# A ninth embedding table picked by one-hot products in a DLRM tower, with raw tables staged in turns and a single buffer for the products

### Which function is being tuned?

```python
e = stack([tbl_f[ids[:, f]] for f in range(26)], axis=1)      # (2048, 26, 128), float32
c = concatenate([dense[:, None, :], e], axis=1)               # 27 features
g = einsum('bfd,bgd->bfg', c, c)[:, IU0, IU1]                 # 351 pairs of each sample
h = concatenate([dense, g, dense], axis=1)                    # (2048, 607)
h = maximum(h @ W_top1 + b_top1, 0)                           # 512
h = maximum(h @ W_top2 + b_top2, 0)                           # 256
y = h @ W_top3                                                # (2048, 1)
```

### What does the change do?

Table 6 moves from the gathered to the picked tables, as a fifth turn of one table with 10 parts; 17 tables are gathered per tile instead of 18, in units of 4, 4, 3, 3 and 3. The tables of turns 0 and 1 are staged in `stage`, those of turn 2 in the last feature slot, and turns 3 and 4 reuse the places of turns 0 and 1 behind their split. The products of one chunk are kept instead of two, so the first batch of a chunk waits until the chunk before has been written. Of the 44 picks of a chunk, 14 lie in the odd slot, between the MLP items, and 30 in the even one. In chunk 0 the one-hots compare with a row number in SBUF instead of a broadcast one in PSUM. Some loads come in another order.

```diff
--- before.py
+++ after.py
@@ -35,7 +35,7 @@
 
 
 
-TURNS = [([8, 9], 8), ([10, 13], 8), ([19, 21], 8), ([0, 1], 10)]
+TURNS = [([8, 9], 8), ([10, 13], 8), ([0, 1], 10), ([19, 21], 8), ([6], 10)]
 PICKED = [f for of_turn, _ in TURNS for f in of_turn]
 PARTS_OF = {f: parts for of_turn, parts in TURNS for f in of_turn}
 GATHERED = [f for f in range(TABLES) if f not in PICKED]
@@ -44,13 +44,16 @@
 PICKS = len(PICK_ITEMS)
 PICK_END = [sum(parts for _, parts in TURNS[:turn + 1]) for turn in range(NT)]
 PART_KINDS = sorted(set(PARTS_OF.values()))
+
+STAGED = (0, 1)
+STAGED_BEHIND = {3: 0, 4: 1}
 PART_AT = {f: sum(PARTS_OF[g] for g in PICKED[:n]) for n, f in enumerate(PICKED)}
 ALL_PARTS = sum(PARTS_OF[f] for f in PICKED)
 RING = 4
 ID_SLOTS = 6
 
 
-UNIT_SIZES = [4, 4, 4, 3, 3]
+UNIT_SIZES = [4, 4, 3, 3, 3]
 NU = len(UNIT_SIZES)
 UNIT_END = [sum(UNIT_SIZES[:u + 1]) for u in range(NU)]
 UNITS = [GATHERED[UNIT_END[u] - UNIT_SIZES[u]:UNIT_END[u]] for u in range(NU)]
@@ -73,7 +76,7 @@
 SPANS = [(c * CHUNK, CHUNK) for c in range(CHUNKS - 1)] + [((TILES - 2 + j) * TILE, TILE) for j in range(2)]
 LAST_Q = len(SPANS) - 2
 SCRATCH_DMAS = 2 * MEMBERS
-ODD_PICKS, SECOND_PICKS = 12, 20
+ODD_PICKS = 14
 L1_ITEMS = [(acc, k) for acc, k in MLP_ITEMS if acc < H1_TILES]
 L2_ITEMS = [(acc, k) for acc, k in MLP_ITEMS if H1_TILES <= acc < ACCS - 1]
 L3_ITEMS = [(acc, k) for acc, k in MLP_ITEMS if acc == ACCS - 1]
@@ -112,12 +115,10 @@
 
     gram = [("gram", t - 1, b) for b in range(GRAM_BATCHES)]
     if t % 2 == 0:
-        first = ODD_PICKS if t > 2 else SECOND_PICKS
-        picks = [("pick", t // 2, n) for n in range(first, PICKS)]
+        picks = [("pick", t // 2, n) for n in range(ODD_PICKS, PICKS)]
         return picks[:4] + gram + picks[4:]
     c = (t + 1) // 2
-    first = ODD_PICKS if t > 1 else SECOND_PICKS
-    picks = [("pick", c, n) for n in range(first)] if c < CHUNKS else []
+    picks = [("pick", c, n) for n in range(ODD_PICKS)] if c < CHUNKS else []
     if t == 1:
         return picks[:2] + gram + picks[2:]
     q = (t - 3) // 2
@@ -125,7 +126,9 @@
     split = [("pairs", q, k) for k in range(PAIR_TILES)]
     if t == TILES - 1:
         return split + gram + one + two
-    return picks[:1] + split + gram + one + picks[1:3] + two + picks[3:] + three
+    half = len(one) // 2
+    return (picks[:2] + split + gram + picks[2:4] + one[:half] + picks[4:7] + one[half:] + picks[7:10] + two
+            + picks[10:] + three)
 
 
 def schedule():
@@ -195,7 +198,7 @@
         row_sb = sb("row_sb", [P, len(PART_KINDS) * max(PART_KINDS)])
         ids_sb = sb("ids_sb", [P, ID_SLOTS, 2 * CHUNK], I32)
         one_hot = sb("one_hot", [P, RING, 2 * CHUNK], F32R)
-        stage = sb("stage", [P, MEMBERS * FEATURES * CHUNK_GROUPS])
+        stage = sb("stage", [P, sum(PARTS_OF[f] for turn in STAGED for f in TURNS[turn][0]) * DIM])
         raw_pairs = sb("raw_pairs", [PAIR_ROWS, PAIR_TILES, CHUNK])
         pairs = sb("pairs", [PAIR_ROWS, 2, PAIR_TILES, CHUNK], F32R)
         wp = sb("wp", [PAIR_ROWS, 2, PAIR_TILES, HID1], F32R)
@@ -211,22 +214,23 @@
 
 
         slot_cols = IN_STRIP * FEATURES * CHUNK_GROUPS
-        gram = stage[:, :].rearrange("r (n m g q) -> r n m g q", n=2, m=IN_STRIP, g=FEATURES)
-        last_at = (CHUNKS - 1) % 2 * slot_cols
-        last_gram = [stage[:, last_at + j * slot_cols // 2:last_at + (j + 1) * slot_cols // 2].rearrange(
+        gram = stage[:, 0:slot_cols].rearrange("r (m g q) -> r m g q", m=IN_STRIP, g=FEATURES)
+        last_gram = [stage[:, j * slot_cols // 2:(j + 1) * slot_cols // 2].rearrange(
             "r (m g q) -> r m g q", m=IN_STRIP, g=FEATURES) for j in range(2)]
 
 
 
         spare = emb[:, EMB_SLOTS - 1].rearrange("d q f s -> d (q f s)")
         raw_tables = []
-        for f in PICKED:
-            home, first = (spare, TURNS[NT - 1][0][0]) if f in TURNS[NT - 1][0] else (stage, PICKED[0])
-            at = (PART_AT[f] - PART_AT[first]) * DIM
-            raw_tables.append(home[:, at:at + PARTS_OF[f] * DIM])
+        for turn, (of_turn, parts) in enumerate(TURNS):
+            before = STAGED_BEHIND.get(turn, turn)
+            home, base = (stage, PART_AT[TURNS[before][0][0]]) if before in STAGED else (spare, 0)
+            for n in range(len(of_turn)):
+                at = (base + n * parts) * DIM
+                raw_tables.append(home[:, at:at + parts * DIM])
+        wxb_at = 2 * max(PART_KINDS) * DIM
+        wxb_sb = spare[:, wxb_at:wxb_at + HID1]
         raw_wp = hidden[0:PAIR_ROWS].rearrange("r m n -> r (m n)").rearrange("r (k n) -> r k n", k=PAIR_TILES)
-        wxb_at = PART_AT[TURNS[NT - 1][0][0]] * DIM
-        wxb_sb = stage[:, wxb_at:wxb_at + HID1]
 
         unit_ps = pb("unit_ps")
 
@@ -325,7 +329,7 @@
                     before, of = divmod(n - ID_SLOTS, NT)
                     sp.wait_ge(one_hot_ready, PICKS * before + PICK_END[of])
                 n0, n1 = turn_tables(turn)[0], turn_tables(turn)[-1] + 1
-                sp.dma_start(ids_sb[:, n % ID_SLOTS, :].rearrange("p (a m) -> p a m", m=CHUNK),
+                sp.dma_start(ids_sb[:, n % ID_SLOTS, 0:(n1 - n0) * CHUNK].rearrange("p (a m) -> p a m", m=CHUNK),
                              picked_ids_c[c][n0:n1].unsqueeze(0).broadcast_to([P, n1 - n0, CHUNK])
                              ).then_inc(ids_in[n % ID_SLOTS], 16)
 
@@ -342,8 +346,8 @@
             def bounce(c):
                 sp.wait_ge(gram_taken, GRAM_BATCHES * CHUNK_TILES * (c + 1))
                 for s in range(MEMBERS):
-                    write_own(sp, gram[:, c % 2], scratch[c % 2], s, scratch_out)
-                    write_wrapped(sp, gram[:, c % 2], scratch[c % 2], s, scratch_out)
+                    write_own(sp, gram, scratch[c % 2], s, scratch_out)
+                    write_wrapped(sp, gram, scratch[c % 2], s, scratch_out)
                 if c:
 
                     sp.wait_ge(mlp_ready, ACCS * (c - 1) + H1_TILES)
@@ -377,6 +381,8 @@
 
             sp.dma_start(index[:, 0, :], ids_t[:, 0, :]).then_inc(index_in[0], 16)
             for turn in range(NT):
+                if turn in STAGED_BEHIND:
+                    sp.wait_ge(low_split, turn_tables(STAGED_BEHIND[turn])[-1] + 1)
                 first, *more = turn_tables(turn)
                 load_table(first)
                 load_ids(0, turn)
@@ -384,11 +390,11 @@
                     load_table(n)
                 if turn == 0:
                     sp.dma_start(index[:, 1:, :], ids_t[:, 1:, :]).then_inc(index_in[1], 16)
-            for t in range(2):
-                load_x(t)
+                if turn == 2:
+                    for t in range(2):
+                        load_x(t)
             sp.dma_start(raw_wp, w_pairs).then_inc(wp_in, 16)
-            for n in range(NT, ID_SLOTS):
-                load_ids(*divmod(n, NT))
+            load_ids(1, 0)
             for dst, src in ((wx_sb[:], w_dense_a), (wxb_sb, w_dense_b), (w2_sb[:], w2), (w3_sb[:], w3),
                              (b1_sb[:], b1), (b2_sb[:], b2)):
                 sp.dma_start(dst, src).then_inc(weights_in, 16)
@@ -397,8 +403,8 @@
                     load_x(t + 1)
                 if t % 2:
                     if t < TILES - 1:
-                        load_ids((t + 1) // 2, NT - 2)
-                        load_ids((t + 1) // 2, NT - 1)
+                        for turn in range(2 if t > 1 else 1, NT):
+                            load_ids((t + 1) // 2, turn)
                     if t == TILES - 1:
                         bounce_tile()
                 else:
@@ -568,7 +574,8 @@
                 n, size = NU * t + u, UNIT_SIZES[u]
                 if u == 0:
                     if t == EMB_SLOTS - 1:
-                        act.wait_ge(low_split, len(PICKED))
+                        act.wait_ge(low_split, turn_tables(2)[-1] + 1)
+                        act.wait_ge(dense_summed, 1)
                     if t >= EMB_SLOTS:
                         act.wait_ge(gram_ready, GRAM_BATCHES * (t - EMB_SLOTS + 1))
                 act.wait_ge(unit_ready, n + 1)
@@ -584,13 +591,11 @@
                 n = GRAM_BATCHES * t + b
                 act.wait_ge(gram_ready, n + 1)
                 c, j = divmod(t, CHUNK_TILES)
-                if b == 0 and j == 0 and c >= 2:
-                    act.wait_ge(scratch_out, 16 * SCRATCH_DMAS * (c - 1))
+                if b == 0 and j == 0 and c:
+                    act.wait_ge(scratch_out, 16 * SCRATCH_DMAS * c)
                 if n == 0:
-                    act.wait_ge(low_split, turn_tables(NT - 1)[0])
-                if t == CHUNK_TILES and b == 0:
-                    act.wait_ge(dense_summed, 1)
-                to = last_gram[j] if c == CHUNKS - 1 else gram[:, c % 2]
+                    act.wait_ge(low_split, len(PICKED))
+                to = last_gram[j] if c == CHUNKS - 1 else gram
                 q0 = b * BATCH_GROUPS + (0 if c == CHUNKS - 1 else j * GROUPS)
                 nc.scalar.copy(to[0:USED_ROWS, :, :, q0:q0 + BATCH_GROUPS],
```

(10 more changed lines are left out.)

### What did one profiled run look like?

The page is one execution under the profiler, slowest core; times in us unless marked ns, Lnnn a source line. Parts: engine busy times, 40 slices in busy tenths (PEclk is TensorE's granted clock), DMA queues, the critical chain, the costliest instruction groups (busy, mean ns, idle before and its releaser), DMA issues.

```text
span 398.9 us, 9363 instructions
## 1 busy us (share of the span) xinstructions
PE 342.2 (86%) x4000; PEld 315.6 (79%) x4000; DVE 201.8 (51%) x351; ACT 136.0 (34%) x285; POOL 277.8 (70%) x292
## 2 busy tenths in 40 slices
PE   0677997989979899798979899899949999879887
PEld 0576996969869798787879798888849998868686
DVE  2799993531749045651749035841719255720231
ACT  3234333233433435143323325243413435332301
POOL 5777777777777777777777777777777777776000
PEclk9988999798998999899999989999979999998996
DMA  6899245655366612773296713654395712644120
GB/s 184 244 305 249 80 92 88 154 142 92 67 150 158 102 53 79 193 115 89 64 148 160 102 53 76 177 131 92 66 156 141 115 53 63 157 114 104 31 41 2
DMA packets 62579, 46.68 MB, mean 117 GB/s; under 512 B 41845, under 2 KB 56405, under 8 KB 62538
## 3 DMA queue, kind: packets, MB, share of 16 engines
q1 hardware_dynamic: 51064, 26.82, 34.3%
q0 software_dynamic: 9216, 18.89, 17.3%
q10 hardware_dynamic: 2258, 0.37, 0.6%
HBM read 38.69 MB, written 7.36 MB: 115 GB/s over the span
## 4 chain that ended last, share of the span: by engine, by line
POOL 41%; PE 24%; issue 15%; DMA 13%; DVE 4%; SPq 2%; ACT 0%; POOLq 0%
POOL rows L428 41%; DMA rows<-tbl,index 11%; PE mlp_ps L526 9%; PE turn_ps L475 8%; PE unit_ps L441 3%; PE gram_ps L458 3%; DMA stage<-tbl 2%; DVE one_hot L684 2%; SPq L334 2%; DVE halves L690 1%; PE turn_ps L545 1%; PE unit_ps L545 0%; POOLq L180 0%; PE row_bank L545 0%; ACT halves L647 0%
## 5 line engine op out<-in xcount | busy, mean ns | idle before, releaser
L428 POOL DMA_INDIRECT rows<-tbl,index x288 | 277.6, 964 | 89.8 <-issue 85.0
L684 DVE TENSOR_TENSOR one_hot<-ids_sb,row_bank 128x512 fp32r<-128x512 int32 x272 | 167.1, 680 | 135.0 <-PE turn_ps L475 132.1
L475 PE MATMUL turn_ps<-one_hot,halves 128*128 128x256 f32 x1088 | 158.4, 302 | 7.8 <-DVE one_hot L684 7.7
L475 PEld LDWEIGHTS turn_ps<-one_hot,halves 128*128 128x128 f32 x1088 | 146.7, 204 | 9.9 <-DVE one_hot L684 8.3
L575 ACT COPY emb<-unit_ps 128x512 f32<-128x512 f32 (+1 forms) x80 | 47.4, 593 | 106.1 <-PE unit_ps L441 103.7
L441 PE MATMUL unit_ps<-eye_sb,rows 128*128 128x128 f32 x288 | 50.3, 296 | 36.9 <-DMA rows<-tbl,index 36.9
L441 PEld LDWEIGHTS unit_ps<-eye_sb,rows 128*128 128x128 f32 x288 | 34.3, 149 | 45.7 <-DMA rows<-tbl,index 29.9
L458 PEld LDWEIGHTS gram_ps<-emb 128*54 128x54 f32 x2048 | 55.0, 131 | 11.0 <-ACT emb L575 7.0
L458 PE MATMUL gram_ps<-emb 128*54 128x54 f32 x2048 | 59.1, 216 | 5.4 <-ACT emb L580 4.4
L526 PE MATMUL mlp_ps<-pairs,wp 117*128 117x256 f32 (+1 forms) x288 | 48.8, 315 | 2.0 <-DVE pairs L709 1.9
L526 PEld LDWEIGHTS mlp_ps<-pairs,wp 117*128 117x128 f32 x288 | 41.1, 203 | 4.7 <-DVE pairs L709 3.1
(11 more groups left out here) (36 smaller groups left out, 52.1 us busy)
## 6 DMA issues: line engine op xcount, KB each, us to landing
ids_sb<-picked_ids SPq DMA_DIRECT2D x32, 256.0 KB, 6.5
gram_scratch<-stage SPq DMA_DIRECT2D x28, 182.2 KB
rows<-tbl,index POOLq DMA_INDIRECT x288
stage<-tbl SPq DMA_DIRECT2D x6, 512.0 KB, 8.6
raw_pairs<-gram_scratch SPq DMA_DIRECT2D x21, 117.0 KB
emb<-tbl SPq DMA_DIRECT2D x2, 640.0 KB, 13.9
gram_scratch<-stage SPq DMA_DIRECT2D x28, 42.2 KB
x_tile<-x_t SPq DMA_DIRECT2D x16, 64.0 KB
```

The costliest lines, as they stand in the source:

```text
L428: nc.gpsimd.indirect_dma_start(out=rows[:, n % ROW_SLOTS, a, :], out_offset=None, in_=tables[f], in_offset=bass.IndirectOffsetOnAxis(ap=in ...
L475: last = nc.tensor.matmul(turn_ps[(NT * c + turn) % 2][:, a * CHUNK:(a + 1) * CHUNK], halves[:, half, at:at + DIM], one_hot[:, (PICKS * c ...
L684: nc.vector.tensor_tensor(one_hot[:, i % RING, 0:size], ids_sb[:, slot, 0:size], row_ps[:, at:at + 1].broadcast_to([P, size]), ALU.is_equa ...
```

### What were the times without the change?

| | before |
|---|---|
| median of 3 executions | 404.59 us |
| profiled execution, its own time | 400.68 us |
| profiled execution, span | 398.9 us |
| TensorE busy | 342.2 us (86%) |
| TensorE weight loads busy | 315.6 us (79%) |
| GpSimd busy | 277.8 us (70%) |
| VectorE busy | 201.8 us (51%) |
| ScalarE busy | 136.0 us (34%) |
| mean granted TensorE clock | 0.94 |

### What was predicted before the run?

The prediction took GpSimd's unbroken gather stream as the bound, with TensorE nearly level: 404.6 - 20 (gathers) + 5 (TensorE) + 1 (start) = 390.6 us. It predicted 390.5 us, range 384 to 397.5.

### What happened to the run time?

The edit saved 3.1% of the run time.

The changed kernel takes 387.06 us (384.75 to 390.14, four executions) against 404.81 us for the kernel before, run with it; the ratio is 0.9691 with a 95% interval of 0.9626 to 0.9756. The ratio compares fast executions alone and the medians all of them, so it isn't the quotient of the two medians (0.956). By the medians the gain is 17.8 us, by the ratio 12.5 us (9.9 to 15.1). In the two later sets of runs the kernel before had medians of 402.89 and 402.63 us, so differences of a few microseconds between sets mean little. The profiled execution of the changed kernel took 390.14 us with a span of 388.3 us; it is the slowest of the four, while that of the kernel before, 400.68 us, is faster than all the others timed with the changed kernel. So the two traces are only 10.6 us apart in their spans.

A forecast was written before the change was run, and what follows sets the result against it.

The forecast's parts named there:

- the single buffer: Products of one chunk kept: costs nothing, as scratch writes are done well before the next chunk's first batch.
- the start: First chunk, VectorE the limit: some 5 us of added work, partly given back; 1 us of the time lost.
- TensorE's share: Ninth table's products, less two transposes: 2 us per chunk more on TensorE, taking 40.2 us to 42.2 to 42.4.
- The 20 us: GpSimd's gather stream: 16 gathers fewer at 1.25 us each, all on the path as long as TensorE keeps up.
- the charge of 5 us: Over the chunks: 0.5 to 1 us lost per chunk with nearly all slack gone, 5 us in all.
- the alternation: GpSimd at 42.5 us per chunk and TensorE at 42.2 to 42.4 take turns as the limit at clock 0.93.
- these 32 us: Behind the last gather near 367 us: last products and last MLP, 32 us, not touched by the change.
- granted clock of 0.93: TensorE's clock assumed after the change, at which it and GpSimd alternate as the limit.
- strongest way to the other side: First chunk stalled 10 us behind staged tables and weights, TensorE's clock falling to keep 45 us per chunk: about 409 us; slower 0.05.

### Why was the prediction right, and where it missed?

**The main cause was named.** The prediction said that GpSimd's stream of row gathers sets the time at 1.25 us each, and that 16 fewer are worth 20 us. With the 16 gathers put back into the changed kernel, their rows unused and everything else left as changed, the kernel took 404.16 us against 402.89 us before the change (ratio 1.0016). With all the rest of the change kept but the ninth table gathered again and not picked it took 406.35 us (ratio 1.0023). So the gain, from 404.81 to 387.06 us with a ratio of 0.9691 (0.9626 to 0.9756), comes from the shorter stream; staging, the single buffer, the cheaper comparisons and the spread are together neutral, which the prediction had said of the single buffer. The forecast of 390.5 us was a gain of 14.1 us; the ratio gives 12.5 us and the medians 17.8. Its steps came less close than its total: the start and TensorE's share were off, as told below, so part of the closeness is luck.

**The 20 us were 17.9 us.** The last gather began at 349.03 us instead of 366.91 us. The prediction took 1 us for the start, as a wait of GpSimd behind the first chunk. No such wait is there (1.5 us of waits for TensorE in all). What was lost instead is longer issues: a gather takes 973 ns on average instead of 964 ns. In the first 50 us 14 gathers behind the first took over 1.05 us, and each of them overlaps an operation of VectorE that reads and writes SBUF: the split of a table, the first chunk's comparisons with a row number in SBUF, or the preparation of MLP weights. In the kernel before 8 gathers were so long, and all 8 overlap such an operation, though only 14 of the 34 gathers of that time do. GpSimd and VectorE in the changed kernel:

```profile
23.65 2.18 POOL L434 DMA_INDIRECT rows<-tbl,index  x1 [0.30 <-issue]
26.13 1.30 POOL L434 DMA_INDIRECT rows<-tbl,index  x1 [0.30 <-issue]
27.74 1.19 POOL L434 DMA_INDIRECT rows<-tbl,index  x1 [0.30 <-issue]
```

```profile
23.52 3.00 DVE L700 TENSOR_TENSOR halves<-emb,halves 128x1280 fp32r<-128x1280 f32 x2 [0.51 <-ACT halves L653]
26.44 2.73 DVE L691 TENSOR_SCALAR one_hot<-ids_sb,row_sb 128x512 fp32r<-128x512 int32 x6
```

With the first chunk's comparisons made against PSUM there were 8 long gathers again, none of them beside comparisons alone. So the start cost about 2 us, not 1, and through a path that the prediction didn't have: VectorE's added work in SBUF at the start goes with a slower GpSimd. How much of the 2 us each operation makes is open; with the comparisons against PSUM the gathers took 972 ns on average, hardly less.

**TensorE's share of the bill stays uncertain, and the two engines didn't take turns.** The prediction gave TensorE 42.2 to 42.4 us per chunk against 42.5 us for the gathers, had the two alternate as the limit, and charged 5 us in all for it. The six chunks between 68.3 and 324.3 us took 42.7 us on average: 41.8 to 42.2 in four, 42.7 in the first and 45.7 in the last. With nine of the ten parts of the ninth table left out, some 17 us less work for TensorE, the time fell only to 384.44 us, with a ratio to the kernel before of 0.9584. So those nine parts cost 2.6 us by the medians, 4.3 us by the ratios and 7.4 us between the two profiled executions (390.14 and 382.75 us); the scatter of a kernel here is some 5 us, and the charge of 5 us is neither confirmed nor refuted. What was wrong is the alternation: TensorE waited for gathered rows only ahead of its first unit, GpSimd waited 1.5 us for TensorE, and TensorE trailed the gathers up to the end. Between the start of the last gather and the end lay 32.0 us before the change, 39.3 us after it, and 29.8 us with the nine parts left out. The prediction had taken these 32 us as untouched.

**The clock was set too low.** The prediction kept a granted clock of 0.93 for a fuller TensorE. The kernel before was granted 0.96 in each of four stretches of 42 us between 95 and 263 us, with 2.7 to 4.1 us of waits for gathered rows in each; the changed kernel had no such wait there, and was granted 1.00, the 2.4 GHz level, in all four (over the whole run 0.97 against 0.94). Between those values lies 4% of 42 us, an estimate of 1.7 us per chunk. Over the whole run no such gain shows. With the 16 gathers put back TensorE did the work of the changed kernel, but with waits; its busy times and those of the others:

```profile
PE 354.5 (88%) x4144; PEld 329.6 (82%) x4144; DVE 226.0 (56%) x432; ACT 138.1 (34%) x302; POOL 281.5 (70%) x292
```

That is 354.5 us against 352.4 us without the waits, 2.1 us less, while two traces with eight picked tables already differ by 3.2 us (342.2 us in the kernel before, 339.0 us with the rest of the change kept). So that the clock paid for a good part of the ninth table is not shown. Not every wait lowers the clock: with nine of the ten parts left out TensorE waited three times between 179 and 221 us, at most 2.2 us each and 4.9 us in all, and was still granted 1.00. After the stop of 6.41 us near 54 us in the changed kernel the clock was 0.56 from 60 to 66 us, near the 1.2 GHz level. The Trainium skill, page "TensorE: Matmul & The Clock Gate", Part 1, says that the clock has two states and falls to the lower after an idle stretch; the trace agrees with it in this 0.56, while the shorter waits at 1.00 show that a gap alone doesn't settle it.

**The start didn't matter as feared.** The prediction's strongest way to the other side had a first chunk stalled by 10 us. TensorE did stop for 6.41 us near 54 us. With the id loads of chunk 1 cut to 16 partitions that stop vanished and the kernel still took 387.68 us, as TensorE then waited 4.55 us for gathered rows ahead of 68.40 us, and at 152 us the two kernels were within 0.4 us of each other. The stop fell where TensorE would otherwise have waited for gathers.

**The spread of picks did nothing that shows.** With the 14 odd picks in the old order the kernel took 387.76 us against 387.06 us, within the scatter. The prediction had given it no term.

**What stays open.** With the first chunk's comparisons made against PSUM again the median was 389.71 us, 2.7 us more, but the trace shows the kernel only 0.6 us later at 61 us and 1.5 us ahead at 323 us, and the ratios overlap (0.9712 and 0.9691). Whether that part is worth anything can't be said from these runs.

### What carries over to other kernels?

When one engine issues at a fixed rate without a break, work taken off its stream is worth its full rate until the next engine is level; compare both per period (here 42.5 us of gathers against 41.8 to 42.7 us of TensorE) before counting. After such a change the chain of waits points at the other engine, yet making that one lighter gives only the few microseconds between the two: 17 us less work on TensorE brought 2.6 us by the medians. An engine whose gaps are filled may also get a higher clock, so its time before the change, measured with gaps, can overstate what the fuller engine will need; by how much is open here.

### What did the runs show of the hardware?

The stop of TensorE near 54 us falls between two products of one pick, with no semaphore between them, and comes ahead of the same nine products in three kernels: 6.41 us in the changed one, 6.92 us with the odd picks in the old order, and 4.04 us with the comparisons against PSUM. It disappears when the id loads issued together near 43 us are made small, so it depends on what is in the DMA queues. Behind it TensorE is slow for a while: 16 products took 3.27 us at 62.76 us, at a granted clock of 0.56, and 2.17 us at 66.11 us, at 1.00. A second stop, of 2.49 us at 286.8 us in the changed kernel, comes while products are written to scratch memory, and it too lies ahead of the same three products (2.81 us with small id loads). The granted clock was 0.66 in the 5 us from 290 us on. The Trainium skill, page "Runtime: NRT & Kernel Launch", section "Instruction fetch mechanics", says that each engine's sequencer streams its instructions in through its own DMA queue. Both stops could be such a fetch held up by other transfers. That is not shown: no run here isolates it.

In all eight traces every gather of the first 50 us behind the first that took over 1.05 us, against 0.94 us for most, overlaps a VectorE operation that reads and writes SBUF. No run isolates which kind of operation does it, or how.

A comparison of the ids of two tables (128x512) took 0.68 us with the row number broadcast from PSUM and two tensor operands, and 0.49 us with the row number as a per-partition scalar in SBUF. Laid end to end, the first kind came every 0.61 us, while TensorE uses one up in 0.48 us (four products, where eight take 0.95 us), so in the long run of picks of the even slot VectorE sets the pace and the wait hides in TensorE's busy time. In the changed kernel VectorE built 27 matrices there without a pause, ten of them of half width:

```profile
242.18 13.70 DVE L694 TENSOR_TENSOR one_hot<-ids_sb,row_bank 128x512 fp32r<-128x512 int32 x27 [0.23 <-PE turn_ps L481]
```

A TensorE that reads 42.00 us busy of 42.00 us is thus not at its peak: in the chain the second 28 products of that run of picks took 3.71 us, at 245.33 us, where at eight in 0.95 us they would take 3.33 us.
